# Moving block steps and two tiles' splits from VectorE to ScalarE and GpSimd, and dividing y in columns in a transformer layer

## The edit

For the first three tiles, even and odd head groups of a pair are laid side by side in rows of `y_pair`: ScalarE copies an even group there, an odd one into `y_odd`, whose rows SyncE's queue moves by DMA into the free 16 rows; the sums go by DMA into `den`, where VectorE spreads and inverts them, and GpSimd multiplies. The rows of W_o are stored in that order, and `proj` reads `y_pair` with neither transpose. The last tile keeps both transposes, with its division in four pieces. For the first 12 blocks, the projection's and the last product's banks are copied out by ScalarE and the two sums, the `EPS` step and two steps of `select` run on GpSimd. For tiles 2 and 3 `ln apply` runs on GpSimd, and `split` becomes a ScalarE copy and four GpSimd operations, at steps three slots apart instead of two. The assignment of banks is computed anew.

```diff
-FFN_SLOTS = [("xd", 0), ("yq", 0), ("y", 1), ("yT", 2), ("yT out", 3), ("proj", 4), ("x1", 5), ("rstd2", 5),
-             ("hT", 7), ("hT out", 8), ("route", 9), ("route out", 10), ("gate", 10), ("route max", 11),
-             ("tanh", 11), ("gated", 11), ("route exp", 12), ("select", 13), ("weigh", 13), ("gT", 15),
-             ("gT out", 16), ("down", 17), ("out", 18)]
-FFN_LENGTH = 19
+FFN_SLOTS = [("xd", 0), ("proj", 1), ("x1 out of bank", 2), ("x1 sum", 2), ("x1", 3), ("rstd2", 3), ("hT", 5), ("hT out", 6),
+             ("route", 7), ("route out", 8), ("gate", 8), ("route max", 9), ("tanh", 9), ("gated", 9), ("route exp", 10),
+             ("select", 11), ("weigh", 11), ("gT", 13), ("gT out", 14), ("down", 15), ("down out", 16), ("out", 16)]
+FFN_LENGTH = 17
+
+LAST_SLOTS = [("xd", 0), ("yq", 0), ("y", 1), ("yT", 2), ("yT out", 3)] + [(name, k + 4) for name, k in FFN_SLOTS[1:]]
 ON_TENSOR = ("columns", "gates", "tr", "qk", "v", "yq", "yT", "proj", "hT", "route", "gate", "gT", "down")
-FFN_PSUM = ("yq", "yT", "proj", "hT", "route", "gate", "gT", "down")
+FFN_PSUM = ("proj", "hT", "route", "gate", "gT", "down")
 TAIL = SUBS * (TILES - 1)
...
             k = 2 + (2 + j) * gap
-            steps += [("qk", j, k), ("split", j, k + 1), ("store", j, k + 1)]
+            steps += [("qk", j, k), ("qk out", j, k + 1), ("split", j, k + 1), ("store", j, k + 2)]
...
 
-PROJECTION_AT, PROJECTION_STEP = {2: 8, 3: slots_before(4) + 8}, 2
+PROJECTION_AT, PROJECTION_STEP = {2: 8, 3: slots_before(4) + 8}, 3
...
+                if turn <= TURNS - GROUPS:
+                    steps.append(("move", turn - 1, 0))
+            if x == NORM_LAG[t > 0] and turn in range(2, TURNS - GROUPS + 1, 2):
+                steps += [("invert", turn // 2 - 1, 0), ("norm", turn // 2 - 1, 0)]
             if SCAN_FIRST:
                 scan_goal(turn, x, slots, scan_up_to)
...
+                elif name == "move":
+
+
+                    p, k = n // GROUPS, n // 2 % 2
+                    sp.wait_ge(y_out, n + 1)
+                    if n >= 4 and n % 2 == 0:
+                        sp.wait_ge(normed, SUBS * (n // 2 - 1))
+                    if n % 2:
+                        sp.wait_ge(moved[0], 16 * (n // 2 + 1))
+                        sp.dma_start(den[1:128:32, k, :], y_odd[HD:128:32, k, :]).then_inc(moved[1], 16)
+                        for h in range(GROUP):
+                            sp.dma_start(y_pair[32 * h + HD:32 * (h + 1), p % 2, k, :],
+                                         y_odd[32 * h:32 * h + HD, k, :]).then_inc(moved[1], 16)
+                    else:
+                        sp.dma_start(den[0:128:32, k, :], y_pair[HD:128:32, p % 2, k, :]).then_inc(moved[0], 16)
...
+                elif name == "ln apply" and n >= LATE:
+                    pool.wait_ge(rstd1, n + 1)
+                    for s in range(SUBS):
+                        pool.tensor_scalar(xin[:, n % 2, s, :], xin[:, n % 2, s, :], mv1[:, n % 2, s, 0:1],
+                                           rs1[:, n % 2, s:s + 1], ALU.subtract, ALU.mult).then_inc(n1, 1)
...
+                elif name == "split" and n >= LATE:
+
+                    i = 2 * CH * n + a
+                    high, low = stage[:, i % STAGE, 0, :], stage[:, i % STAGE, 1, :]
+                    both = xin[:, n % 2, 0:2, :].rearrange("p s d -> p (s d)")
+                    pool.wait_ge(qk_copied, 2 * CH * (n - LATE) + a + 1)
+                    link(pool.tensor_scalar(high, low, float(-HIGH_BITS), None, ALU.mult))
+                    link(pool.tensor_tensor(both, low, high, ALU.add))
+                    link(pool.tensor_tensor(high, both, high, ALU.subtract))
+                    pool.tensor_tensor(low, low, high, ALU.subtract).then_inc(qk_split, 1)
...
+                elif name == "norm":
+                    p, k = 2 * n // GROUPS, n % 2
+                    pool.wait_ge(inverted, n + 1)
+                    for q in range(SUBS):
+                        cols = slice(TOK * q, TOK * (q + 1))
+                        pool.tensor_tensor(y_pair[:, p % 2, k, cols], y_pair[:, p % 2, k, cols], den[:, k, cols],
+                                           ALU.mult).then_inc(normed, 1)
+                elif name == "x1 sum" and n < TAIL:
+                    ws = ws_of(n)
+                    pool.wait_ge(xd_in[ws_at(n)], 16 * uses_of(n))
+                    pool.wait_ge(x1_copied, n + 1)
+                    pool.tensor_tensor(ws.xd, ws.yn, ws.xd, ALU.add).then_inc(x1_sum, 1)
+                elif name == "out" and n < TAIL:
+                    ws = ws_of(n)
+                    pool.wait_ge(down_copied, n + 1)
+                    pool.tensor_tensor(ws.res, ws.res, ws.xd, ALU.add).then_inc(res_ready, 1)
                 elif name == "rstd2":
...
+                    if n < TAIL:
+                        link(pool.tensor_scalar(ws.ve, ws.mv[:, 1:2], EPS, None, ALU.add))
...
+                    if n < TAIL:
+                        link(pool.tensor_tensor(ws.wexp[:, 0, :], ws.e16[:, 0:EXPERTS], ws.left[:, 0:EXPERTS],
+                                                ALU.subtract))
+                        link(pool.tensor_scalar(ws.wexp[:, 1, :], ws.wexp[:, 0, :], ws.rsm[:, 2:3], None, ALU.mult))
...
+                elif name == "qk out":
+                    i = 2 * CH * n + a
+                    act.wait_ge(qk_psum, i + 1)
+                    act.wait_ge(stored[i % STAGE], 16 * (i // STAGE))
+                    act.activation(stage[:, i % STAGE, 1, :], bank_of("qk", n, a), ACT.Copy).then_inc(qk_copied, 1)
...
+                    if n % 2 and n >= 4:
+                        act.wait_ge(moved[1], 80 * (n // 2 - 1))
+                    elif p >= 2:
+                        act.wait_ge(proj_psum, SUBS * (p - 1))
+                    act.activation(y_of(n), bank[:, ACC, :], ACT.Copy).then_inc(y_out, 1)
+                elif name == "x1 out of bank" and n < TAIL:
+                    act.wait_ge(proj_psum, n + 1)
+                    if ws_before(n) >= 0:
+                        act.wait_ge(res_out[ws_at(n)], 16 * uses_of(ws_before(n)))
+                    act.activation(ws_of(n).yn, bank_of("proj", n)[:, 0:DM], ACT.Copy).then_inc(x1_copied, 1)
+                elif name == "down out" and n < TAIL:
+                    act.wait_ge(down_psum, n + 1)
+                    act.activation(ws_of(n).res, bank_of("down", n)[:, 0:DM], ACT.Copy).then_inc(down_copied, 1)
...
+                elif name == "invert":
+                    dve.wait_ge(moved[1], 80 * (n + 1))
+                    link(dve.stream_shuffle(den[:, n % 2, :], den[:, n % 2, :], [0] * HD + [1] * HD))
+                    dve.reciprocal(den[:, n % 2, :], den[:, n % 2, :]).then_inc(inverted, 1)
...
-                    dve.tensor_tensor(ws.yn.rearrange("p (h d) -> p h d", d=HD), y[:, :, 0:HD],
-                                      ws.rden.unsqueeze(2).broadcast_to((128, HEADS, HD)),
-                                      ALU.mult).then_inc(y_ready, 1)
+
+                    for g in range(GROUPS):
+                        heads = slice(GROUP * g, GROUP * (g + 1))
+                        to = ws.yn[:, 128 * (g // 2):128 * (g // 2 + 1)].rearrange("p (h o d) -> p h o d", o=2, d=HD)
+                        ins = dve.tensor_tensor(to[:, :, g % 2, :], y[:, heads, 0:HD],
+                                                ws.rden[:, heads].unsqueeze(2).broadcast_to((128, GROUP, HD)), ALU.mult)
+                    ins.then_inc(y_ready, 1)
...
-                    dve.tensor_tensor(ws.xd, bank_of("proj", n)[:, 0:DM], ws.xd, ALU.add).then_inc(x1_sum, 1)
+                    if n >= TAIL:
+                        dve.wait_ge(xd_in[ws_at(n)], 16 * uses_of(n))
+                        dve.wait_ge(proj_psum, n + 1)
+                        dve.tensor_tensor(ws.xd, bank_of("proj", n)[:, 0:DM], ws.xd, ALU.add).then_inc(x1_sum, 1)
...
                     dve.reciprocal(ws.rsm[:, 2:3], ws.rsm[:, 1:2])
                     link(dve.max(ws.top8, ws.e16[:, 0:EXPERTS]))
                     link(dve.tensor_copy(ws.top2[:, 0:2], ws.top8[:, 0:2]))
-                    link(dve.match_replace(out=ws.left, in_to_replace=ws.top2,
-                                           in_values=ws.e16, imm_value=0.0))
-                    link(dve.tensor_tensor(ws.wexp[:, 0, :], ws.e16[:, 0:EXPERTS], ws.left[:, 0:EXPERTS],
-                                           ALU.subtract))
-                    dve.tensor_scalar(ws.wexp[:, 1, :], ws.wexp[:, 0, :], ws.rsm[:, 2:3], None,
-                                      ALU.mult).then_inc(selected, 1)
+                    ins = dve.match_replace(out=ws.left, in_to_replace=ws.top2, in_values=ws.e16, imm_value=0.0)
+                    if n >= TAIL:
+                        link(ins)
+                        link(dve.tensor_tensor(ws.wexp[:, 0, :], ws.e16[:, 0:EXPERTS], ws.left[:, 0:EXPERTS],
...
                     ins.then_inc(mixed, 1)
                 elif name == "yq":
-                    t, q = n // SUBS, n % SUBS
```

(100 more changed lines are left out.)

23 lines of the change are left out of this document (12 added, 11 removed).

## The program it belongs to

```python
def _layernorm(x, axis=-1, eps=1e-05): ...            # (x - mean) / sqrt(var + eps)

def attn(x, W_qkv, W_o):                              # 16 heads of 16
    q, k, v = to_heads(jnp.split(x @ W_qkv, 3, axis=-1))
    attn = jnp.einsum('bhqd,bhkd->bhqk', q, k) / math.sqrt(16)
    attn = jax.nn.softmax(attn + alibi_bias + causal_mask, axis=-1)
    y = jnp.einsum('bhqk,bhkd->bhqd', attn, v)
    return jnp.einsum('bsd,de->bse', y.transpose(0, 2, 1, 3).reshape(bsz, seq_len, n_embd), W_o)

def ffn(x, G, gate_w, up_w, down_w, lora_A, lora_B):  # 8 experts of 32, top 2, LoRA rank 16
    scores = jax.nn.softmax(jnp.einsum('bsh,he->bse', x, G), axis=-1)
    value, indices = jax.lax.top_k(scores, 2)
    w = jnp.einsum('bsk,bske->bse', value, one_hot(indices, 8))
    gated = jax.nn.silu(jnp.einsum('bsh,efh->bsef', x, gate_w)) * jnp.einsum('bsh,efh->bsef', x, up_w)
    out = jnp.einsum('bsef,bse,ehf->bsh', gated, w, down_w)
    return out + jnp.einsum('bser,bse,ehr->bsh', jnp.einsum('bsh,erh->bser', x, lora_A), w, lora_B)

sa, ca, ga, sb, cb, gb = (silu(c) @ wmod) in six parts # ga, gb: sign kept, size at least 0.25
h = _layernorm(x) * (1 + ca) + sa
x = x + ga * attn(h, W_qkv, W_o)
h = _layernorm(x) * (1 + cb) + sb
return x + gb * ffn(h, ...)                           # x: 1 x 2048 x 256, float32
```

## Where the time went without the edit

| what | value |
|---|---|
| time, median of 3 runs | 652.07 us |
| the profiled execution's own time, and its span | 653.26 us, 651.5 us |
| TensorE matmuls busy | 589.4 us, 90% |
| VectorE busy | 441.5 us, 68% |
| ScalarE busy | 358.3 us, 55% |
| GpSimd busy | 54.9 us, 8% |
| mean granted clock | 0.944 of full speed |
| chain that ended last | PE 61%, DVE 13%, ACT 3%, issue 2%, POOL 2% |
| VectorE, y of a block (L901, L902) | 255 ns and 425 ns |
| VectorE, sum of x1 (L909), and of out (L944) | 424 ns each |
| VectorE, ve of a block (L913) | 154 ns |
| VectorE, last two steps of select (L929, L931) | 173 ns and 231 ns |
| VectorE, one 128x256 piece of `ln apply` (L840) | 409 ns |
| ScalarE, copy of 256 columns from a bank (L781), of 512 (L741) | 385 ns, 598 ns |
| GpSimd, normalize 128x256 (L702) | 1228 ns |

### Profiler output for the unedited kernel

One profiled execution on the slowest core, in us unless ns is written; L12 is line 12 of the kernel. 1 busy time (PEld: TensorE's weight loads), 2 busy tenths in 40 slices (PEclk: granted clock), 3 DMA queues, 4 the chain that ended last, 5 costly groups with the idle time before them and its releaser, 6 DMA issues.

```text
span 651.5 us, 13967 instructions
## 1 busy us (share of the span) xinstructions
PE 589.4 (90%) x5424; PEld 288.8 (44%) x5424; DVE 441.5 (68%) x756; ACT 358.3 (55%) x754; POOL 54.9 (8%) x85
## 2 busy tenths in 40 slices
PE   7786859988999998799999999999999999998977
PEld 4444535444445444344444444344444444443454
DVE  2573736878685778987887888777678877831145
ACT  1102323345544654366677677677767676767732
POOL 1000000301010101001001001001001010101042
PEclk7886759998999999799999999999999999998999
DMA  6726735333262611010010010010010000000010
GB/s 192 161 87 88 225 86 158 123 88 90 65 185 40 116 32 36 1 44 2 10 36 3 10 36 2 2 43 3 3 44 2 18 1 19 2 13 7 9 34 32
DMA packets 22911, 34.99 MB, mean 54 GB/s; under 512 B 3800, under 2 KB 10840, under 8 KB 22712
## 3 DMA queue, kind: packets, MB, share of 16 engines
q1 hardware_dynamic: 20940, 31.73, 18.3%
q10 hardware_dynamic: 1908, 2.38, 2.1%
HBM read 23.34 MB, written 11.80 MB: 54 GB/s over the span
## 4 chain that ended last, share of the span: by engine, by line
PE 61%; DVE 13%; ACT 3%; issue 2%; POOL 2%; DVEq 0%; ACTq 0%
PE bank L1116 18%; PE bank L1096 12%; PE bank L1069 9%; DVE part_max L878 8%; PE bank L1176 4%; PE bank L1194 4%; PE bank L1091 3%; ACT probs L754 2%; PE bank L1150 2%; PE bank L1065 2%; PE bank L1132 1%; PE bank L1166 1%; PE bank L1187 1%; PE bank L1040 1%; PE bank L1030 1%
## 5 line engine op out<-in xcount | busy, mean ns | idle before, releaser
L754 ACT ACTIVATE probs<-bank 128x512 f32<-128x512 f32 (+1 forms) x576 | 297.5, 573 | 155.4 <-PE bank L1096 145.8
L878 DVE TENSOR_REDUCE part_max<-bank 128x2 f32<-128x1024 f32 (+3 forms) x302 | 315.8, 1069 | 93.6 <-PE bank L1069 91.8
L1116 PE MATMUL bank<-probs,vt 128*17 128x256 f32 (+1 forms) x2432 | 177.6, 370 | 2.5 <-ACT yT_sb L777 2.4
L1096 PE MATMUL bank<-qaug,kaug 54*128 54x512 f32 (+3 forms) x640 | 147.8, 463 | 2.5 <-DVE part_max L878 1.4
L1069 PE MATMUL bank<-kaug,qaug 52*128 52x512 f32 (+3 forms) x640 | 134.3, 424 | 15.4 <-DMA qaug<-qk_parts 6.7
L1096 PEld LDWEIGHTS bank<-qaug,kaug 54*128 54x128 f32 x640 | 62.9, 191 | 70.9 <-issue 41.0
L1069 PEld LDWEIGHTS bank<-kaug,qaug 52*128 52x128 f32 x640 | 65.6, 195 | 29.5 <-issue 11.6
L1116 PEld LDWEIGHTS bank<-probs,vt 128*17 128x17 f32 x2432 | 42.5, 96 | 74.7 <-issue 52.5
L1091 PE MATMUL bank<-halves_sb 64*128 64x128 bf16 x512 | 38.3, 229 | 12.9 <-DMA qaug<-shift_rows 7.0
L1065 PE MATMUL bank<-halves_sb 64*128 64x128 bf16 x512 | 38.8, 230 | 10.3 <-DVE part_max L878 7.0
L1091 PEld LDWEIGHTS bank<-halves_sb 64*128 64x128 bf16 x512 | 15.5, 97 | 51.8 <-issue 23.9
(11 more groups left out here) (124 smaller groups left out, 426.8 us busy)
## 6 DMA issues: line engine op xcount, KB each, us to landing
qk_parts<-stage SPq DMA_DIRECT2D x16, 512.0 KB, 3.3
kaug<-qk_parts SPq DMA_DIRECT2D x42, 128.0 KB, 4.0
qaug<-qk_parts SPq DMA_DIRECT2D x72, 64.0 KB
work_sb<-x SPq DMA_DIRECT2D x14, 128.0 KB, 2.2
out<-work_sb SPq DMA_DIRECT2D x14, 128.0 KB, 1.8
xin<-x SPq DMA_DIRECT2D x3, 512.0 KB, 4.2
vt<-wmod SPq DMA_DIRECT2D x2, 512.0 KB, 4.3
wqkv_sb<-wqkv SPq DMA_DIRECT2D x1, 768.0 KB, 7.7
```

What stands on the lines that cost most here:

```text
L754: act.activation(probs[:, at + par, 0:w], bank[:, BANK["scores", m + par, 0], 0:w], ACT.Exp, scale=SCALE).then_inc(exp_done, 1)
L878: ins = dve.tensor_reduce(part_max[:, n % 2, :, SUBS * pr + s, c], bank[:, first:first + 2, 0:w], AX.X, ALU.max)
L1096: ins = pe.matmul(bank[:, BANK[name, m + par, 0], col:col + w], kaug[rows, 2 * g + pr, TOK * kb:TOK * (kb + 1)], qaug[rows, 2 * g + pr, TO ...
L1116: ins = pe.matmul(bank[32 * hh:32 * hh + VC, ACC, query:query + w], vt[:, kb, GROUP * g + hh, :], probs[:, GROUP * (chunk % RING_CHUNKS) + ...
```

## Measured

Change in run time: +4.2%.

The changed kernel takes 681.81 us, the median of 4 runs (678.04 to 691.82), against 654.18 us of the kernel before in the same rounds: a ratio of 1.042, 95% interval 1.0367 to 1.0473. It is slower by some 28 us. The ratio leaves out the run of 691.82 us, a slow one at a granted clock of 0.903. The profiled execution took 682.32 us, its span is 680.5 us, the mean granted clock fell from 0.944 to 0.92.

A forecast was written before the change was run, and what follows sets the result against it. TensorE was taken to bound the turns. From 652 us, 11 went for transposes and 5 for waits on VectorE, and 5 came back (GpSimd splits 4, tail about 1): 641 us, range 631 to 654.

The forecast's parts named there:

- the price of an inversion: On VectorE: six inversions of 512 columns, two operations each, some 8 us, estimated from 692 ns for 512 columns.
- VectorE isn't the bound, so only waits count: In the turns: 39 us of work leaves VectorE, but only 5 us of TensorE's waits return, mostly in the second stretch.
- The rival named for slower: At hT and gT, 12 blocks wait for longer chains, or shift rows come late: 660 us; slower by over 1% 0.11.
- The 4 us set aside for a split on GpSimd ahead of a block: First stretch, tile 3 projected: normalization or weighing behind a GpSimd split holds TensorE at a block's next transposes, 4 us lost.
- the forecast's 5.5: On GpSimd: a split is four passes of 512 columns, about 5.5 us, from 617 ns for 256 columns.
- over 90% free in each stretch: On GpSimd in the three stretches of the turns: over 90% of each was taken as free.
- The gain for the transposes: On TensorE: 48 transposes of yq and 24 of yT leave, 13 us by busy time, taken as 11 us.
- the forecast had 1 us for it: In the tail: the divided y adds about 1 us.

## Looking back

### Why the prediction was wrong

The forecast was 641 us, faster; the kernel took 681.8 us, 4.2% slower.

- **The main cause: the reciprocal on VectorE.** The change divides y in columns by six inversions of a 128x512 tile. A reciprocal of that shape takes 3.35 us, with the shuffle before it 4.1 us in which VectorE empties no bank of scans. In the changed kernel's trace TensorE then waits (3.0 to 5.3 us behind each; 2.3 us of the longest wait are VectorE's own, for rows that the DMA moves) and afterwards runs at half clock (6 us behind the one followed closely, 3 to 13 us behind the others from turn 4 on). With the reciprocal replaced by a copy the kernel took 656.9 us, 25 us less. The kernel before with nothing but five such shuffles and reciprocals added took 682.1 us, 28.5 us more. So the inversions are enough for the loss, and without the reciprocal it is nearly gone.
- **The step that failed first: the price of an inversion.** It was put at two operations, some 8 us for six, from a subtraction of 512 columns that took 692 ns. It measured 24.5 us. The trace before had two groups of reciprocals, from which the price could have been estimated:

```profile
L901 DVE RECIPROCAL work_sb<-bank 128x16 f32<-128x16 f32 x14 | 3.6, 255 | 11.0 <-PE bank L1132 10.8
...
L924 DVE RECIPROCAL rsm<-rsm 128x1 f32<-128x1 f32 x16 | 2.5, 155 | 1.2 <-ACT e L796 1.2
```

Fifteen further columns cost 100 ns, 6.7 ns each, though one group reads a bank and the other does not. Carried on to 512 columns that is an estimate of 3.6 us. The runs gave 953 ns for 128 columns and 3352 ns for 512, so 6.25 ns for each further column, where a reduction from a bank takes about 1.0 ns (1222 ns for 1024 columns, 689 for 512). The Trainium skill, "VectorE: DVE Perf Modes", section "First, the fixed hardware budget", says that reciprocal is done by iterative-divide operations with a repeat count of 8. The trace agrees in kind, with the slope above. Read ahead of the forecast, that sentence would have raised the question.

- **The step that failed next: "VectorE isn't the bound, so only waits count", with 5 us to win.** VectorE was at 82% in the stage of tile 3, and a share of 82% is not 18% free at a given moment: TensorE's order is fixed and seven banks hold a few scans, so that VectorE has some 0.3 us to spare in a slot of 1.6 us (an estimate from that share). Cut in four pieces in neighbouring slots, the inversion stayed nearly as dear (676.2 us); four slots apart about half of its price was gone (668.9 us). The waits did not fall even without the reciprocal, when VectorE was busy for 29 us less than in the kernel before (times in us; the waits are all that the profile puts down to VectorE, added up):

| profiled execution | span | TensorE busy | TensorE waits for VectorE | granted clock |
|---|---|---|---|---|
| the kernel before | 651.5 | 589.4 | 23.4 | 0.944 |
| five inversions added to it | 680.5 | 600.9 | 40.2 | 0.925 |
| the changed kernel | 680.5 | 591.6 | 47.9 | 0.920 |
| inversions in four neighbouring pieces | 676.5 | 593.1 | 42.8 | 0.916 |
| pieces four slots apart | 666.2 | 582.8 | 42.4 | 0.943 |
| a copy for the reciprocal | 656.4 | 585.1 | 31.7 | 0.935 |
| that, and the load of x earlier | 650.1 | 581.1 | 29.8 | 0.940 |

- **What the clock adds was left out.** The forecast had no term for what TensorE loses after a wait. The table shows its size. Five inversions added to the kernel before lengthen the waits for VectorE by 16.8 us, and the same 5424 matmuls are busy for 11.5 us longer; together that is the loss. Spreading the pieces from neighbouring slots to four slots apart left the waits as they were and took 10.3 us of busy time away.
- **The rival named for slower was the wrong one.** It was that each block waits for the longer chain through ScalarE and GpSimd, or that the shift rows come late behind it in SyncE's queue. TensorE's waits for GpSimd come to 7.1 us in the whole span, before and after, and those for the shift rows to 7.0 us before and 6.0 after. GpSimd's share of the chain that ended last did rise from 2% to 6%, but with a copy for the reciprocal it is 6% as well. The 4 us set aside for a split on GpSimd ahead of a block did not show there either. The splits cost 5.3 us each. That is near the forecast's 5.5, but its row, 617 ns for 256 columns, gives 4.9 when doubled for each of four passes; and GpSimd, read as over 90% free in each stretch, was 88% free in the first (14.39 us busy of 117).
- **The gain for the transposes was sized about right.** The forecast took 11 us for the two groups of transposes that leave each of 12 blocks. In the trace before, the starts on TensorE tell what they take of its order, as for this block:

```profile
341.30 0.66 PE L1132 MATMUL bank<-idf,yT_sb 128*128 128x128 f32 x4
341.89 0.49 PE L1096 MATMUL bank<-qaug,kaug 54*128 54x512 f32 x2
...
344.43 0.44 PE L1141 MATMUL bank<-idf,work_sb 128*128 128x128 f32 x2
344.80 0.50 PE L1096 MATMUL bank<-qaug,kaug 54*128 54x512 f32 x2
```

Here it is 0.59 and 0.37 us, and over the 12 blocks 11.7 us, one of them at half clock. How much of it arrived is less sure: turns 9, 11, 13 and 14, which hold no inversion, are together 3.1 us shorter after the change, where the starts of their four blocks give 3.8.

- **Where the rest went.** Without the reciprocal the kernel was still at 656.9 us, and not near 641. The load of x, moved to two slots ahead of its reader, cost 5 us once (651.7 us with it three slots earlier, still without the reciprocal). That leaves some 11 us to the forecast. TensorE's waits for VectorE, which were to fall by 5 us, are 6.4 us longer in that last kernel than in the kernel before, which is as much; why they grew was not tried, and the new assignment of banks and ScalarE's added copies were not taken apart. Against the kernel before, that last kernel is 7.4 us shorter over turns 7 to 10 and 2.0 us shorter over turns 11 to 15, but 1.5 us longer up to turn 4, 4.1 us longer over turns 4 to 6 and 2.5 us longer in the tail. In turn 4 VectorE waits for the rows that the DMA moves (first line, the run with a copy for the reciprocal, 143 to 182 us), and TensorE for VectorE (second line); which part of the change costs the remainder of these turns was not tried.

```profile
DVE den L996 <- DMA y_pair<-y_odd: 2.3, 1, 2.3
...
PE bank L1201 <- DVE part_max L977: 2.4, 1, 2.4
```

The tail is 3.4 us longer in the changed kernel, where the forecast had 1 us for it. The last of the moved blocks now ends by a copy and a GpSimd sum, and its store to HBM is what the division of the tail's second block waits for in the chain after the change; the chain before has no such piece:

```profile
644.38 0.28 ACT work_sb L876
644.73 0.74 POOL work_sb L774
645.49 2.55 DMA out<-work_sb
648.13 0.27 DVE work_sb L1004
```

VectorE waits 1.8 us there, and its first sum of x1 in the tail starts 7.2 us after the start of the last copy of y, where it was 4.6 us before. The store is not the whole cause: with a copy for the reciprocal that division waited 0.9 us for TensorE and not for the store, and the tail still took 37.0 us. What else makes it longer was not tried.

### What to carry to other kernels

Price an operation by rows of the same operation, not of the same shape: a reciprocal over 512 columns cost 3.35 us where a subtraction cost 0.69, and two short reciprocals of the trace before (155 ns for 1 column, 255 for 16) point to 3.6. Where an engine with 82% load feeds the bound engine through a few buffers, a piece of 4 us in its queue cost more than its length here, since the bound engine first waited and then ran at half clock. Pieces of it in neighbouring slots brought little; spread four slots apart they left the waits and gave back the clock. When a chain is shortened, keep the distance between a load and its first reader.

### What the hardware showed that was not expected

Twenty microseconds of VectorE's work, in five pieces of 4.1 us, cost 28.5 us of the kernel's time, more than their length: TensorE's longest wait behind each was 2.6 to 3.7 us, and in the 7 to 14 us behind them its granted clock was 0.50 to 0.52. The same work of VectorE in pieces of 1.24 us left TensorE's waits for it at 42.8 and 42.4 us, whether the pieces stood in neighbouring slots or four slots apart, but the granted clock was 0.916 in one and 0.943 in the other. A reciprocal of float32 on VectorE took 0.155 us for 1 column, 0.255 for 16 (from a bank), 0.95 for 128 and 3.35 for 512: all four lie within 5 ns of 0.153 us plus 6.25 ns a column.
